# Another order of the instructions in the second phase of a two-layer kernel

### Which function is being tuned?

```python
x = L0_attn_inputs                                  # 16 x 512 x 128
xn = layernorm(x)
# attention within blocks of 512 tokens, one projection for Q, K and V
Q = xn @ Wq + bq
s = softmax(Q @ Q.T / sqrt(128)) @ Q
# soft mixture of 64 experts with 32 slots each
logits = (xn @ phi_w.T + phi_b)                     # 8192 tokens x 2048 slots
D = softmax(logits, over the slots of an expert)
C = softmax(logits, over the experts)
X = tanh(layernorm(clip(sum over tokens of D * xn)))
g = silu(C @ (X @ expert_w + expert_b))
x = x + s * g
xn = layernorm(x)
# gated linear recurrence along the sequence
i, r = sigmoid(xn @ W_ig.T + b_ig), sigmoid(xn @ W_rg.T + b_rg)
a = exp(8 * r * log(sigmoid(lam) + 1e-8))
h[t] = a[t] * h[t-1] + sqrt(1 - a*a + 1e-6)[t] * (i * (xn @ W_in.T))[t]
s = rmsnorm(h) @ W_out.T
# gated feed-forward with the tokens shifted by one
xr, xk = mu_r*xn + (1-mu_r)*xn_prev, mu_k*xn + (1-mu_k)*xn_prev
g = silu(sigmoid(xr @ W_r.T) * (square(relu(xk @ W_k.T)) @ W_v.T))
return x + s * g
```

### What does the change do?

In the first phase the fillers ahead of the first transpose become 14 (6 before). In the second phase no instruction is added or taken away: the calls in the lists of all engines stand in another order, in the loops and in the written-out ends. Every Tanh and every Ln of ScalarE comes behind a request for its own table, as before. `weigh` is one quarter of attention times values, `turn` the transpose of a quarter of the probabilities, `turn_high` and `turn_low` its split into high and low part (`pth`, `ptl`).

In the order of the diff: TensorE's fillers, the DMA queue's loop, TensorE's loop and end, ScalarE's loop and the first part of its end, VectorE's loop and the first part of its end, and GpSimd's loop. The rest of the ends is reordered in the same way.

```diff
@@ -265,7 +265,7 @@
 FIRST = 2
 PARTS = 2
 HEAD_FILL = 20
-MAX_FILL = 6
+MAX_FILL = 14
 def step(g):
@@ -1199,9 +1199,9 @@
         load_exps(e, g)
 for i in range(-2, NB + 3):
+    load_x(i)
     exps(i + 1, 2)
     exps(i + 1, 4)
-    load_x(i)
     exps(i + 1, 3)
     exps(i + 1, 5)
     exps(i + 1, 6)
@@ -1436,53 +1436,53 @@
     combine(i - 2, 11)
     turn(i - 2, 1)
     exps_turned(i - 2, 13)
-    combine(i - 2, 12)
     exps_turned(i - 2, 14)
     weigh(i - 2, 0)
+    combine(i - 2, 12)
     turn(i - 2, 2)
     combine(i - 2, 13)
     exps_turned(i - 2, 15)
     exps_turned(i - 1, 0)
     decay_gate(i - 3)
     weigh(i - 2, 1)
+    combine(i - 2, 14)
     turn(i - 2, 3)
     exps_turned(i - 1, 1)
-    combine(i - 2, 14)
     combine(i - 2, 15)
     weigh(i - 2, 2)
     weigh(i - 2, 3)
+    input_gate(i - 3)
     exps_turned(i - 1, 2)
-    input_gate(i - 3)
-    input_product(i - 3)
+    exps_turned(i - 1, 3)
     project(i - 1)
     combine(i - 1, 0)
-    exps_turned(i - 1, 3)
     combine(i - 1, 1)
     ffn_k(i - 3)
+    input_product(i - 3)
     values(i - 1)
     exps_turned(i - 1, 4)
     scores(i - 1, 0)
     combine(i - 1, 2)
     scores(i - 1, 1)
     exps_turned(i - 1, 5)
+    combine(i - 1, 3)
     ffn_r(i - 3)
+    scores(i - 1, 2)
     exps_turned(i - 1, 6)
-    combine(i - 1, 3)
-    scores(i - 1, 2)
     combine(i - 1, 4)
     ffn_v(i - 3)
+    exps_turned(i - 1, 7)
     combine(i - 1, 5)
-    exps_turned(i - 1, 7)
     combine(i - 1, 6)
     exps_turned(i - 1, 8)
+    scores(i - 1, 3)
     state_mean(i - 3)
-    scores(i - 1, 3)
+    state_out(i - 3)
     combine(i - 1, 7)
     exps_turned(i - 1, 9)
-    combine(i - 1, 8)
     exps_turned(i - 1, 10)
     mean(i - 2)
-    state_out(i - 3)
+    combine(i - 1, 8)
     combine(i - 1, 9)
     exps_turned(i - 1, 11)
@@ -1492,16 +1492,16 @@
 variance(LAST - 1)
 combine(LAST, 10)
 combine(LAST, 11)
+exps_turned(LAST, 13)
 turn(LAST, 1)
-exps_turned(LAST, 13)
-combine(LAST, 12)
 exps_turned(LAST, 14)
 weigh(LAST, 0)
+combine(LAST, 12)
 turn(LAST, 2)
+weigh(LAST, 1)
 combine(LAST, 13)
 exps_turned(LAST, 15)
 decay_gate(LAST - 1)
-weigh(LAST, 1)
 turn(LAST, 3)
 combine(LAST, 14)
 combine(LAST, 15)
@@ -1509,29 +1509,29 @@
 weigh(LAST, 3)
 ffn_k(LAST - 1)
 last_mean(0)
-input_gate(LAST - 1)
 last_variance(0)
 last_mean(1)
+input_gate(LAST - 1)
+last_variance(1)
 input_product(LAST - 1)
-last_variance(1)
+last_decay_gate(0)
 last_input_gate(0)
-last_input_product(0)
-last_decay_gate(0)
 ffn_r(LAST - 1)
 last_decay_gate(1)
 last_ffn_r(0)
 last_input_gate(1)
+last_input_product(0)
+ffn_v(LAST - 1)
 last_ffn_k(0)
-ffn_v(LAST - 1)
+state_mean(LAST - 1)
+last_ffn_k(1)
 last_input_product(1)
-last_ffn_k(1)
-state_mean(LAST - 1)
 last_ffn_v(0)
+last_ffn_r(1)
+state_out(LAST - 1)
 last_ffn_v(1)
-state_out(LAST - 1)
-last_ffn_r(1)
+last_state_out(0)
 last_state_mean(0)
-last_state_out(0)
 last_state_out(1)
 last_state_mean(1)
@@ -1779,28 +1779,28 @@
 for i in range(-2, NB):
     chunk_high(i - 1, 4)
+    probabilities(i - 1, 0)
     next_factors(i)
-    probabilities(i - 1, 0)
     chunk_high(i - 1, 5)
+    probabilities(i - 1, 1)
     ffn_r_tanh(i - 3)
-    probabilities(i - 1, 1)
-    chunk_high(i - 1, 6)
     scaled(i - 1, 0)
     state_squares(i - 3)
+    chunk_high(i - 1, 6)
     scaled(i - 1, 1)
+    chunk_high(i - 1, 7)
     probabilities(i - 1, 2)
-    chunk_high(i - 1, 7)
-    scaled(i - 1, 2)
+    ffn_tanh(i - 3)
     chunk_high(i - 1, 8)
-    ffn_tanh(i - 3)
     log_table(i - 1)
     state_log(i - 3)
+    scaled(i - 1, 2)
+    state_inverse(i - 3)
     chunk_high(i - 1, 9)
     probabilities(i - 1, 3)
     chunk_high(i - 1, 10)
     scaled(i - 1, 3)
     squares(i - 2)
-    state_inverse(i - 3)
     chunk_high(i - 1, 11)
     turn_high(i - 1, 0)
     chunk_high(i - 1, 12)
@@ -1817,8 +1817,8 @@
     chunk_high(i, 0)
     decay_tanh(i - 2)
     decay(i - 2)
+    decay_squares(i - 2)
     turn_high(i - 1, 3)
-    decay_squares(i - 2)
     chunk_high(i, 1)
     y_tanh(i - 1)
     log_table(i - 1)
@@ -1835,46 +1835,46 @@
     ffn_k_squares(i - 2)
+probabilities(LAST, 0)
 chunk_high(LAST, 4)
-probabilities(LAST, 0)
 chunk_high(LAST, 5)
 ffn_r_tanh(LAST - 2)
+scaled(LAST, 0)
 probabilities(LAST, 1)
 chunk_high(LAST, 6)
-scaled(LAST, 0)
+scaled(LAST, 1)
 state_squares(LAST - 2)
-scaled(LAST, 1)
 probabilities(LAST, 2)
 chunk_high(LAST, 7)
+ffn_tanh(LAST - 2)
+chunk_high(LAST, 8)
+log_table(LAST)
 scaled(LAST, 2)
-chunk_high(LAST, 8)
-ffn_tanh(LAST - 2)
-log_table(LAST)
+probabilities(LAST, 3)
+chunk_high(LAST, 9)
+scaled(LAST, 3)
+chunk_high(LAST, 10)
 state_log(LAST - 2)
-chunk_high(LAST, 9)
-probabilities(LAST, 3)
-chunk_high(LAST, 10)
-scaled(LAST, 3)
 squares(LAST - 1)
 state_inverse(LAST - 2)
 chunk_high(LAST, 11)
 turn_high(LAST, 0)
 chunk_high(LAST, 12)
 deviation_log(LAST - 1)
+deviation_inverse(LAST - 1)
+chunk_high(LAST, 13)
+turn_high(LAST, 1)
+chunk_high(LAST, 14)
 tanh_table(LAST)
-deviation_inverse(LAST - 1)
...
@@ -2160,32 +2160,32 @@
         join_inverse(e, b)
 for i in range(-2, NB):
+    ffn_silu(i - 3)
     chunk_low(i - 1, 8)
     row_max(i - 1, 3)
-    ffn_silu(i - 3)
     chunk_low(i - 1, 9)
     weights(i - 1, 3)
+    state_normalised(i - 3)
     chunk_low(i - 1, 10)
-    state_normalised(i - 3)
+    gate_second(i - 3)
     chunk_low(i - 1, 11)
     turn_low(i - 1, 0)
     chunk_low(i - 1, 12)
-    gate_second(i - 3)
     output(i - 3)
     normalise(i - 2)
     turn_low(i - 1, 1)
     normalised_split(i - 2)
     chunk_low(i - 1, 13)
     chunk_low(i - 1, 14)
+    mix_k(i - 2)
     turn_low(i - 1, 2)
     chunk_low(i - 1, 15)
-    mix_k(i - 2)
     chunk_low(i, 0)
+    mix_r(i - 2)
     turn_low(i - 1, 3)
+    chunk_low(i, 1)
     next_max(i + 1)
-    chunk_low(i, 1)
     one_minus(i - 2)
-    mix_r(i - 2)
     silu_y(i - 1)
     residual(i - 1)
     project_split(i)
@@ -2194,87 +2194,87 @@
     gated(i - 2)
     value_low(i)
     row_max(i, 0)
+    scan_input(i - 2)
+    row_max(i, 1)
+    weights(i, 0)
     chunk_low(i, 4)
-    row_max(i, 1)
-    scan_input(i - 2)
-    weights(i, 0)
     scan(i - 2)
     chunk_low(i, 5)
     weights(i, 1)
     row_max(i, 2)
     chunk_low(i, 6)
     ffn(i - 2)
+    next_inverse(i + 1)
     weights(i, 2)
-    next_inverse(i + 1)
     chunk_low(i, 7)
 chunk_low(LAST, 8)
...
@@ -2326,17 +2326,17 @@
     e.tensor_tensor(KR[:, half(h)], KR[:, half(h)], KR[:, half(h)], ALU.mult).then_inc(S["ka"])
 for i in range(-2, NB):
-    gate_attended(i)
-    query_low(i + 1)
     next_shifts(i + 2)
     if i < 0:
         exps_weighed(i + 1, 2)
+    gate_attended(i)
+    query_low(i + 1)
     exps_weighed(i + 1, 3)
     next_sums(i + 2)
     exps_weighed(i + 1, 4)
     exps_weighed(i + 1, 5)
+    next_weights(i + 2)
     exps_weighed(i + 1, 6)
-    next_weights(i + 2)
     exps_weighed(i + 1, 7)
     exps_weighed(i + 2, 0)
     normalised_low(i)
```

More of the change, by code:

```diff
@@ L1863, in scalar2 @@
                 deviation_log(LAST - 1)
+                deviation_inverse(LAST - 1)
+                chunk_high(LAST, 13)
+                turn_high(LAST, 1)
+                chunk_high(LAST, 14)
                 tanh_table(LAST)
-                deviation_inverse(LAST - 1)
[L1866 to L1869, removed]
                 turn_high(LAST, 2)
                 scaled_r(LAST - 1)
+                scaled_k(LAST - 1)
                 chunk_high(LAST, 15)
                 decay_tanh(LAST - 1)
+                turn_high(LAST, 3)
                 decay(LAST - 1)
-                turn_high(LAST, 3)
+                y_tanh(LAST)
                 decay_squares(LAST - 1)
-                y_tanh(LAST)
                 log_table(LAST)
@@ L1889, in scalar2 @@
                 input_tanh(LAST - 1)
+                ffn_k_squares(LAST - 1)
                 last_decay_tanh(0)
                 last_input_tanh(0)
-                ffn_k_squares(LAST - 1)
                 last_decay(0)
+                ffn_r_tanh(LAST - 1)
+                last_decay_squares(0)
                 last_decay_tanh(1)
-                ffn_r_tanh(LAST - 1)
                 last_ffn_r_tanh(0)
                 last_decay(1)
-                last_decay_squares(0)
+                last_input_tanh(1)
                 last_decay_squares(1)
-                last_input_tanh(1)
                 state_squares(LAST - 1)
@@ L1903, in scalar2 @@
                 last_input_log(0)
-                state_log(LAST - 1)
                 last_input_log(1)
                 last_input_root(0)
+                state_log(LAST - 1)
+                last_input_root(1)
                 tanh_table(LAST)
-                last_input_root(1)
+                last_ffn_r_tanh(1)
                 state_inverse(LAST - 1)
-                last_ffn_r_tanh(1)
                 ffn_tanh(LAST - 1)
@@ L1915, in scalar2 @@
                 log_table(LAST)
+                last_state_log(0)
                 last_state_squares(1)
-                last_state_log(0)
                 last_state_inverse(0)
@@ L2213, in vector2 @@
```

(54 more changed lines are left out.)

### What does the profiler show before the change?

The page is one execution under the profiler, slowest core; times in us unless marked ns, Lnnn a source line. Parts: engine busy times, 40 slices in busy tenths (PEclk is TensorE's granted clock), DMA queues, the critical chain, the costliest instruction groups (busy, mean ns, idle before and its releaser), DMA issues.

```text
span 1187.0 us, 17743 instructions
## 1 busy us (share of the span) xinstructions
PE 1150.2 (97%) x5149; PEld 795.2 (67%) x5149; DVE 1049.5 (88%) x1608; ACT 981.2 (83%) x2128; POOL 958.6 (81%) x770
## 2 busy tenths in 40 slices
PE   6999999999999999999979999999999999999996
PEld 5666666666666666666457777777777777777773
DVE  7999999999999999999756888888888888888887
ACT  5877877777676767676658999999999999999997
POOL 3999999898999999999687777878777788877741
PEclk9999999999999999999999999999999999999998
DMA  4435435434423432343744444343444434444420
GB/s 131 158 144 200 151 130 188 158 116 168 166 104 149 158 150 103 149 157 150 220 167 152 133 142 143 117 150 126 142 142 143 137 120 134 142 128 142 140 71 18
DMA packets 125263, 167.36 MB, mean 141 GB/s; under 512 B 7536, under 2 KB 102000, under 8 KB 125040
## 3 DMA queue, kind: packets, MB, share of 16 engines
q1 hardware_dynamic: 123984, 165.71, 40.9%
q10 hardware_dynamic: 1184, 0.53, 0.2%
HBM read 90.71 MB, written 75.50 MB: 140 GB/s over the span
## 4 chain that ended last, share of the span: by engine, by line
PE 44%; DVE 2%; issue 2%; ACT 1%; POOL 1%; POOLq 0%; DVEq 0%; ACTq 0%
PE ct L1229 9%; PE yac L1242 5%; PE yac L1240 5%; PE yac L1239 5%; PE at L1289 2%; PE at L1277 1%; PE at L1278 1%; PE at L1275 1%; PE at L1302 1%; PE at L1299 1%; PE at L1300 1%; PE lp L1350 1%; PE lp L1319 1%; PE lp L1311 1%; PE lp L1370 1%
## 5 line engine op out<-in xcount | busy, mean ns | idle before, releaser
L146 POOL TENSOR_TENSOR exp_slots_loaded<-exp_slots_loaded,slot_max 128x1024 f32<-128x1024 f32 x128 | 323.0, 2544 | 7.2 <-DMA exp_slots_loaded<-exp_slots 3.9
L868 POOL TENSOR_TENSOR dd<-ed,rz 128x512 f32<-128x512 f32 x256 | 267.2, 1049 | 24.8 <-ACT rz L698 23.7
L573 PE MATMUL acc<-dd,xns 128*128 128x512 f32 x512 | 261.2, 592 | 0.7 <-POOL dd L868 0.7
L1927 DVE TENSOR_TENSOR clo<-ct,chi 128x512 fp32r<-128x512 f32 x256 | 171.7, 681 | 24.6 <-ACT chi L1595 21.9
L176 POOL TENSOR_TENSOR ch<-exp_slots_loaded 128x512 f32<-128x512 f32 x128 | 165.6, 1294 | 31.4 <-ACT exp_slots_loaded L676 30.6
L805 DVE TENSOR_REDUCE mr<-lg 128x16 fp32r<-128x512 f32 x256 | 167.7, 682 | 18.9 <-PE lg L514 16.5
L667 ACT ACTIVATE ed<-lg 128x512 f32<-128x512 f32 x256 | 145.5, 594 | 40.5 <-PE lg L550 38.6
L676 ACT ACTIVATE exp_slots_loaded<-lg 128x512 f32<-128x512 f32 x256 | 145.5, 594 | 26.1 <-PE lg L559 24.2
L1595 ACT ACTIVATE chi<-ct 128x512 fp32r<-128x512 f32 x256 | 147.6, 597 | 12.6 <-PE ct L1229 9.4
L1229 PE MATMUL ct<-identity,exp_slots_loaded 128*128 128x128 f32 x1024 | 151.4, 273 | 5.5 <-POOL exp_slots_loaded L146 3.1
L821 DVE TENSOR_REDUCE zd<-ed 128x32 f32<-128x1024 f32 x128 | 154.2, 1205 | 1.5 <-ACT ed L667 1.5
(11 more groups left out here) (317 smaller groups left out, 2514.5 us busy)
## 6 DMA issues: line engine op xcount, KB each, us to landing
exp_slots<-exp_slots_loaded SPq DMA_DIRECT2D x128, 512.0 KB, 3.4
exp_slots_loaded<-exp_slots SPq DMA_DIRECT2D x128, 512.0 KB, 3.5
xns<-xn_rows SPq DMA_DIRECT2D x128, 64.0 KB, 1.9
b_xraw<-in_xT SPq DMA_DIRECT2D x16, 256.0 KB, 3.8
out_t<-b_ti SPq DMA_DIRECT2D x15, 256.0 KB, 2.1
expert_w_late<-in_expert_w SPq DMA_DIRECT2D x5, 512.0 KB, 10.9
xn_rows<-slot_sum SPq DMA_DIRECT2D x8, 256.0 KB, 2.5
expert_w_early<-in_expert_w SPq DMA_DIRECT2D x3, 512.0 KB, 6.1
```

Of the source, the lines that this page charges most:

```text
L146: e.tensor_tensor(rows, rows, joined(SM, b)[:, h].unsqueeze(2).broadcast_to([P, TPB, GC * EPC, NP]), ALU.mult).then_inc(s_we)
L573: e.matmul(acc[k][:, :], xns[v % RX][:, :], dd[v % RX][:, bank(k)], start=tile == 0, stop=tile == NT - 1, skip_group_check=True).then_inc( ...
L868: e.tensor_tensor(dd[v % RX][:, bank(k)].rearrange("q (n p) -> q n p", p=NP), ed[v % RD][:, bank(k)].rearrange("q (n p) -> q n p", p=NP), ...
L1927: e.tensor_tensor(clo[g % RC][:, :], ct[c % 2][:, :], hi_f32(chi[g % RC][:, :]), ALU.subtract).then_inc(c_l)
```

### How fast was the old version?

| what | us |
|---|---|
| median of 3 runs | 1185.35 (1184.81 to 1188.62) |
| profiled execution | 1189.12, span 1187.0 |
| TensorE busy in the span | 1150.2 (97%) |
| VectorE | 1049.5 (88%) |
| ScalarE | 981.2 (83%) |
| GpSimd | 958.6 (81%) |
| second phase, about | from 610 to 1187 |
| one transpose of 128 columns in the loop's chain | 0.109 (0.87 for 8) |
| one multiplication of 512 columns there (fp32r) | 0.23 |
| one fp32 multiplication of 512 columns there (two pieces) | 0.86 |

### Did it help?

The kernel needs nearly the same time, 0.43% less.

The kernel after took 1181.29 us (median of 5, 1180.06 to 1182.16) beside 1186.97 us (median of 5) for the kernel before: ratio 0.9957, 95% interval 0.9945 to 0.9968, so 3.8 to 6.5 us less. The profiled execution took 1181.29 us with a span of 1179.1 us (1189.12 and 1187.0 before, so the trace of the kernel before is that of an execution 2.2 us over its median); TensorE was busy 1150.5 us (98%), VectorE 1029.6 (1049.5 before), ScalarE 984.0, GpSimd 964.2.

A forecast was written before the change was run, and what follows sets the result against it. The prediction took TensorE to bound the second phase's loop. From 1185.35 us it subtracted 2 for the loop, 1 for the fillers and 1 for the end, forecasting 1181.4 us, with a range of 1175 to 1189 us.

The forecast's parts named there:

- 2 us in the loop: Second phase's loop: covering two short TensorE waits saves 0.24 us in some 14 blocks, at most about 3, say 2 us.
- 1 from the fillers: First phase: eight more fillers fit TensorE's 2.44 us idle time and avoid the lower clock; 1 us reaches the end.
- 1 from the end: Written-out end: dependencies rule there, and issuing ready work of block 14 and the other half earlier gives 1 us.
- TensorE bounds the loop: Second phase's loop: TensorE sets the pace, busy 100.00 of 100 us against 97.56 of ScalarE, at full clock.
- the 0.2 us a block: Second phase's loop: most another order can win, as counted work gives 34.8 us against a measured period of 34.99.
- combine(12), put between weigh(0) and the turn: TensorE's loop: this placement should cover both waits, turn 0.60 instead of 0.44 us and combine 0.31 instead of 0.23.
- one trace's low clock: First phase: TensorE has 0.66 of its clock after idling 2.44 us; more fillers might give 1.5 us or so.
- ready work is issued earlier: Written-out end: reason given for 1 us there, with TensorE busy 8.06 and ScalarE 8.27 of 10 us.
- The way to end slower: Loop: ScalarE, with under 1 us slack a block, may stall TensorE, ending near 1190 us; chance of slower 0.19.
- ScalarE's squares ahead of turn_high(3): Loop: squaring the decay there may make weigh(3) or combine(15) stall TensorE 0.5 us a block, 7 us in 14 blocks.

### Why the prediction's time was right and its reasons were not

The forecast was 1181.4 us, and 1181.29 was measured. That they agree to 0.1 us is luck. Of the forecast's three terms (2 us in the loop, 1 from the fillers, 1 from the end) the first came out as 0.1 us and the second showed no gain, the entry into the second phase, which it did not count, gave about as much as these two were to give, and the end gave more than its term. The sum also started from 1185.35 us, the median of three runs; over five it is 1186.97, so the gain was 5.7 us and not the 4 us of the sum.

**The cause.** The gain lies in the way into the second phase and in the way out. Into it: one profiled execution each gives 35.29 us before and 32.14 after from the first turned chunk to the projection of block 1. GpSimd had stood 2.67 us in `query_low`, with a weighing behind it that was free to start, and TensorE then idled 2.63 us for it and had 0.83 of its clock for a stretch of 10 us. With that one weighing put ahead of `query_low` and nothing else changed the piece took 31.24 us, and the kernel was faster by 1.9 us (ratio 0.9985, 0.9976 to 0.9994). With all orders new but GpSimd's it took 37.40 us, so it is GpSimd's order that wins there, and the others cost 0.9 to 2.1 us. Out of it: 62.73 us before and 59.38 after from the last projection to the end. The new ends alone gave nothing measurable (0.9997, 0.9988 to 1.0006); with the old ends put back into the new kernel this stretch was 2.2 us longer than with the new ones in the trace, and the kernel took 1183.04 us, so the new ends work only behind the new loops.

**The loop: 2 us expected, 0.1 measured** (486.46 and 486.35 us for 14 blocks; without the first of them 454.76 and 455.36, so the steady loop won nothing). That TensorE bounds the loop was right (100.00 of 100 us busy before and after), and no order that was run won more than the 0.2 us a block that the prediction allowed. The step that failed is that combine(12), put between weigh(0) and the turn, would cover the wait (a turn is the transpose of a quarter of the probabilities, weigh its product with the values). It had stood between turn(1) and turn(2) already, only ahead of weigh(0); the work between those two turns stayed the same, 2.80 us from start to start before and 2.82 after. The two short waits of TensorE at turn(2) and at the product behind it are still there, 0.61 and 0.30 us (0.60 and 0.31 before). What turn(2) waits for hangs on turn(1): ScalarE's row of that stretch after the change, and VectorE's:

```profile
827.52 1.28 ACT L1712 ACT_TABLE_LOAD   x1
828.82 0.63 ACT L1610 ACTIVATE b_ty<-b_ty 128x512 f32<-128x512 f32 x1
829.36 0.58 ACT L1567 ACTIVATE pth<-at 128x512 fp32r<-128x512 f32 x1
...
829.48 0.69 DVE L1977 TENSOR_TENSOR xn<-lp,b_ty 128x512 f32<-128x512 f32 x1 [1.12 <-ACT b_ty L1610]
830.09 0.68 DVE L1958 TENSOR_TENSOR ptl<-at,pth 128x512 fp32r<-128x512 f32 x1
```

The copy of turn(1) stands behind a table load and an Exp, and its low part ends at 830.77, just ahead of turn(2) at 830.83. Before, the same five instructions stood in the same order. That another order of them would remove the stall was only read from the rows and not tried.

**The fillers: 1 us expected, no gain measured** (1186.16 beside 1185.96 us with 14 fillers alone, ratio 0.9989 to 1.0013, which does not exclude a gain of 1 us). The error was to take one trace's low clock, 0.66 from 20 to 25 us, as fixed in its place. With 14 fillers it was 0.76 from 14 to 20 us and 1.00 after, and two kernels with 6 fillers showed the same picture (0.72, then 1.00).

**The end: 1 us expected, 3.35 measured** in the traces. The direction was right, the size was not, and the reason given, that ready work is issued earlier, leaves out the collisions of VectorE with GpSimd: the last scan of the loop's kind (VectorE's recurrence along the tokens) took 3.52 us before and 2.18 after, a product behind it 2.59 and 0.68. TensorE's wait of 0.84 us behind that scan is gone; how much of the 3.35 us is the collisions was not measured.

**The entry: left out of the sum, 3.15 us measured.** It was in the diff, as the third weighing that now stands ahead of `query_low`, and the window of 610 to 620 us of the kernel before, with TensorE busy 8.63 of 10 us at 0.83 of its clock, pointed to it.

**The way to end slower** was seen on the wrong engine. ScalarE's squares ahead of turn_high(3) did no harm of that size: the steady block took 35.03 us beside 34.98, and not 0.5 us more. The danger was between VectorE and GpSimd: with GpSimd's new order alone the kernel took 1201.87 us (1.0126), with all but it 1209.63 (1.0196), and in their traces the scan (1.37 us before) met one of GpSimd's weighings in every block, took 3.52 and 3.17 us, and TensorE waited for the low part of a chunk (`clo`) that VectorE makes behind it, 0.9 and 1.4 us a block.

### What carries over to other kernels?

Count what stands between the producer of a wait and its consumer, not what stands next to the consumer: a call moved within that distance covers nothing. Look at the trips before and after the steady loop first when the loop's bounding engine is full, since there an in-order engine may wait with ready work behind it. Orders of different engines are one setting: half of a retuned order can cost more (16 and 24 us here) than the whole of it wins (5.7 us), so it is to be timed whole.

### What did the runs show of the hardware that was not expected?

In these traces the scan of VectorE, whose inputs lie in SBUF, and a weighing of GpSimd wait for each other to the end. The scan ends about 1.08 us behind the end of GpSimd's instruction, and is recorded as 1.37, 1.47, 2.18, 3.17 or 3.52 us by what GpSimd has under way when it comes; a weighing takes 2.40 us and 3.30 where the scan was first. `clo`, which reads one input from PSUM, stayed at 0.63 to 0.69 us in the loop beside all of these. The Trainium skill, page "SBUF — State Buffer", section "Who interferes with whom", says that a VectorE instruction with two SBUF inputs and a GpSimd instruction that reads SBUF contend for a shared port pair that is held for the whole instruction, and that "Issue order, not op shape, decides who blocks." The traces agree that one waits for the whole of the other, and mostly on the order: where the weighing is recorded first (826.32, scan 826.60) the scan took 3.18 us, and where the scan is first (817.82, weighing 818.07) the weighing took 3.30. In the scans of 3.52 us the scan is recorded 0.04 to 0.05 us ahead of the weighing and yet waited for it, so these rows don't show which of the two was issued first.

A table load took 1.28 us in all runs. The Trainium skill, page "ScalarE: Activation LUTs", section "What ACT_TABLE_LOAD costs", gives about 1283 ns for the load itself; the trace agrees (1283 ns mean). The same section adds about 1380 ns of drain, 2.66 us in all; here the Exp starts 0.02 us behind the end of the load, and the instruction ahead of the load ends 0.02 us before it, so the measured switch took 1.3 us.
